# Denominators' products at the end of every fourth unit

## What was changed

In units with s % 4 = 2, TensorE leaves the denominators' products out of their place behind the context, and issues them at the end of the unit, behind the transposes of the context and the piece. All other units keep their order; no wait, buffer or operand is changed.

```diff
                         context(bb, bb % 2, u)
-                        denominators(bb, u)
+                        if s % GROUP != 2:
+                            denominators(bb, u)
                     if s % GROUP != 3 and lagged(b, s, 7):
                         transpose_ctx(*before(b, s, 7))
...
                     if s % GROUP == 3 and lagged(b, s, 7):
                         transpose_ctx(*before(b, s, 7))
+                    if s % GROUP == 2 and lagged(b, s, 2):
+                        denominators(bb, u)
```

## What the kernel has to compute

```python
q, k, v = (split_heads(x @ W.T + b) for W, b in ...)          # 4 heads of 32
scores = einsum('bhnd,bhjcd->bhnjc', q, kc) / sqrt(32)         # j: 8 blocks of 128 keys
scores = where(mask == 0, -10, clip(scores, -10, 10))
attn = softmax(scores, axis=-1)                                # over each block alone
ctx = einsum('bhnjc,bhjcd->bhnd', attn, vc)
out = layernorm(ctx @ Wo.T + bo + x) * gamma + beta
...
out = sum over the top 2 of 8 experts of w_e * (gelu(y @ W1[e] + b1[e]) @ W2[e] + b2[e])
```

## Baseline

| | |
|---|---|
| median of three runs | 961.42 us |
| profiled execution: its own time / its span | 960.51 us / 958.4 us |
| TensorE (PE) busy | 843.1 us, 88% |
| VectorE (DVE) busy | 724.5 us, 76% |
| ScalarE (ACT) busy | 635.3 us, 66% |
| GpSimd (POOL) busy | 604.9 us, 63% |
| ps_d products, L434 | 133.8 us in 1024 instructions, 16.0 us idle before them |

### Profiler output for the unedited kernel

The page is one execution under the profiler, slowest core; times in us unless marked ns, Lnnn a source line. Parts: engine busy times, 40 slices in busy tenths (PEclk is TensorE's granted clock), DMA queues, the critical chain, the costliest instruction groups (busy, mean ns, idle before and its releaser), DMA issues. The chain is left out here.

```text
span 958.4 us, 22623 instructions
## 1 busy us (share of the span) xinstructions
PE 843.1 (88%) x6326; PEld 564.2 (59%) x6326; DVE 724.5 (76%) x1901; ACT 635.3 (66%) x1298; POOL 604.9 (63%) x613
## 2 busy tenths in 40 slices
PE   4599999999999999999999999320999999899996
PEld 1245444544445444445445444220999999899996
DVE  4878888888888888888987997424667776566764
ACT  4497879779779779779779667020656565456653
POOL 4415547478788678788778677675555554455554
PEclk9799999999999999999999999555999999899999
DMA  9574234134234234244134103514554332333340
GB/s 286 141 161 97 62 71 109 43 101 124 64 104 121 65 102 121 66 107 120 40 105 127 35 31 95 176 54 117 132 129 112 108 104 69 106 103 107 95 114 25
DMA packets 94166, 97.06 MB, mean 101 GB/s; under 512 B 18751, under 2 KB 69578, under 8 KB 94048
## 3 DMA queue, kind: packets, MB, share of 16 engines
q1 hardware_dynamic: 82000, 70.63, 29.6%
q0 software_dynamic: 10176, 22.18, 7.1%
q10 hardware_dynamic: 1872, 2.82, 0.9%
HBM read 40.90 MB, written 25.98 MB: 70 GB/s over the span
## 5 line engine op out<-in xcount | busy, mean ns | idle before, releaser
L637 DVE SCALAR_TENSOR_TENSOR probs<-ps_s,cap 128x1024 f32<-128x1024 f32 x256 | 304.9, 1211 | 29.0 <-PE ps_s L415 28.4
L500 ACT ACTIVATE probs<-probs 128x1024 f32<-128x1024 f32 x256 | 258.2, 1052 | 16.6 <-DVE probs L637 15.7
L1168 ACT ACTIVATE hidT<-ps_h,b_now 128x128 f32<-128x128 f32 x568 | 162.0, 368 | 114.3 <-PE ps_h L1128 79.0
L923 POOL TENSOR_TENSOR ctx_n<-ctx_n,prod 128x512 f32<-128x512 f32 x112 | 144.2, 1287 | 78.2 <-DVE prod L659 77.6
L415 PE MATMUL ps_s<-q_stack,k_stack 128*128 128x512 f32 x512 | 158.5, 431 | 11.1 <-DMA k_stack<-ctx_n 5.9
L1128 PE MATMUL ps_h<-xT,w_now 128*128 128x128 f32 x1136 | 153.2, 279 | 4.2 <-DVE xT L1187 4.2
L1138 PE MATMUL ps_y<-probs,hidT 128*128 x1136 | 152.0, 277 | 0.1
L434 PE MATMUL ps_d<-probs,place 128*32 128x512 f32 x1024 | 133.8, 594 | 16.0 <-ACT den_sb L512 15.9
L1128 PEld LDWEIGHTS ps_h<-xT,w_now 128*128 128x128 f32 x1136 | 141.2, 196 | 4.4 <-DVE xT L1187 4.4
L506 ACT ACTIVATE ctx_sb<-ps_c 128x512 f32<-128x512 f32 x128 | 75.8, 592 | 101.1 <-PE ps_c L425 98.3
L1138 PEld LDWEIGHTS ps_y<-probs,hidT 128*128 128x128 f32 x1136 | 139.5, 194 | 0.6 <-issue 0.6
(11 more groups left out here) (144 smaller groups left out, 1034.0 us busy)
## 6 DMA issues: line engine op xcount, KB each, us to landing
q_stack<-part SPq DMA_DIRECT2D x256, 64.0 KB
k_stack<-part SPq DMA_DIRECT2D x224, 64.0 KB
rows<-sorted_scratch SPq DMA_DIRECT2D x71, 129.0 KB, 2.2
rows<-sorted_scratch SPq DMA_DIRECT2D x71, 65.0 KB, 1.9
rows<-mid_scratch SPq DMA_DIRECT2D x71, 64.0 KB
x_res<-x_dram SPq DMA_DIRECT2D x8, 512.0 KB
x_in<-x_dram SPq DMA_DIRECT2D x7, 512.0 KB, 4.1
probs<-adjT_dram ACTq DMA_DIRECT2D x4, 512.0 KB, 7.2
```

The lines of the kernel that those rows point to most:

```text
L500: act.activation(buf, buf, ACT.Exp).then_inc(probs_ready, 1)
L637: dve.scalar_tensor_tensor(out=probs[:, u % RING, 2 * hp:2 * hp + 2, :], in0=ps_s[hp][:, :, :], scalar=-CLIP, in1=c, op0=ALU.max, op1=ALU. ...
L923: pool.tensor_tensor(dst, dst, prod[:, u % 2, :, :], ALU.add).then_inc(summed, 1)
L1168: act.activation(hidT[:, n % 2, m, :], ps_h[n % 2][m // 2][:, m % 2 * P:m % 2 * P + P], ACT.Gelu, bias=b1_now[:, n % 4, m:m + 1]).then_inc ...
```

## Measured

The edit hardly moved the run time (+0.4%).

The changed kernel takes 965.1 us (median of 17 runs, 962.84 to 967.62) where the kernel before, run beside it, takes 961.59 us (17 runs). The ratio is 1.004, with a 95% interval of 1.003 to 1.0051: slower by about 4 us, where 1 to 2 us less were forecast. The profiled execution took 965.1 us, with a span of 963.0 us. Between 100 and 600 us the granted TensorE clock is 1.00 (the 2.4 GHz level) in both traces, so the clock is not the cause.

The account below looks back on a forecast made before the run. TensorE was taken to set the pace in the attention phase. A gain of 3.2 us in unit 14 against 1.4 us of switches gave 1 to 2 us less: 960.0 us, range 957.4 to 962.6 us.

Parts of the forecast that it names:

- the price of a switch: Attention phase: one more switch between column-tiled and full products in each of some 28 units, 0.05 us each, 1.4 us.
- the wait in units 2 and 6 is handed on: Units 2 and 6: the piece needs ScalarE's copy behind that of ps_d, so the wait moves and is not shortened.
- the gain of unit 14: Unit 14: its piece (yT) needs nothing so late, so the 0.45 us wait goes, seven times, 3.2 us.
- the way to a slower kernel: Switch costs 0.2 us, also in unit 10: 5.6 us against 3.2 us, 963.8 us; chance of slower by over 0.2% 0.09.

## Review

### Why the prediction was wrong

- **Main cause.** The rows know full products (128\*128: scores, transposes, output projection) and column-tiled ones (128\*32: context and denominators). TensorE's list got two more steps between the two kinds, one each way, in each of the changed units, about 0.3 us a unit, and in units 2 and 6 no saved wait stands against them. With the denominators moved in units 2 and 6 alone the kernel took 965.91 us against 960.68 us, the whole of the loss; with units 10 and 14 alone it took 961.15 us, no measurable change.
- **The step that failed: the price of a switch.** The prediction counted one more switch between the two kinds in each of 28 units and put it at 0.05 us, 1.4 us in all; no row or run shows that figure, and two steps, there and back, cost 0.32 us. With the denominators moved in units 0, 4, 8 and 12 instead, unit 8, in which TensorE waits for nothing, took 4.12 us in place of 3.80 us. With the transposes and the piece exchanged in the same units, both full products, it stayed at 3.80 us, so it is not the rearrangement as such. Nor is it that the denominators come late: with those of units 2, 6, 10 and 14 put beside the next unit's, so that no step is added, units 10 and 11 of the first batch, where nothing waits, took 8.97 us, against 8.95 us before and 9.30 us in the changed kernel. In unit 2 the forecast had the next scores 1.80 us behind the start of the output projection (0.81 + 0.99 us); they came after 2.05 us (1.06 + 0.99 us), as the column-tiled denominators follow the projection later than scores do. The projection itself also started 0.15 us behind the end of the copy it waited for, where the forecast put it at about that end.
- **Right: the wait in units 2 and 6 is handed on.** The prediction said that ScalarE copies the turned context (cT) or the turned input (xT) directly behind ps_d, so that the piece, which needs it, waits in the denominators' stead. The wait for ps_d fell from 15.9 to 0.5 us, and the pieces of units 2 and 6 waited 5.6 and 6.4 us. But it took these units to come out even; unit 2 came out 0.32 us longer (5.61 us for 5.29 us).
- **Right in kind, too high: the gain of unit 14.** Forecast was the wait of 0.45 us less the switch; measured were 0.23 us a batch for units 14 and 15 together, as the two steps cost more. The wait also stands in six batches and not in seven as forecast: 2.7 us in all, not 3.2 us.
- **Not foreseen, in favour: unit 10.** It pays 0.44 us, but unit 11 gives 0.41 us back, since its transposes of the denominators no longer wait for VectorE (0.25 us before). The prediction had named, as the way to a slower kernel, a switch of 0.2 us in all 28 units, unit 10 included, 963.8 us. The dear switch came true, at 0.32 us; that unit 10 pays for nothing did not.
- **The sum.** A middle batch changes by +0.34 (units 2, 3), +0.31 (6, 7), +0.02 (10, 11) and -0.23 us (14, 15): from 71.26 to 71.69 us. Six such batches of 0.43 us are 2.6 us. The first batch, where units 6, 10 and 14 show no wait for ps_d to save, pays 1.2 us (0.70 us of it in units 6 and 7, where q's product now waits 0.64 us), and the last some 0.1 us: 3.9 us, where the medians differ by 3.5 us. The sum is rough: the profiled execution of the kernel before has in one batch a wait of 1.34 us for VectorE in unit 3 that the changed kernel's has not, and it is not shown whether every execution has it.
- **What decides is the place, not the steps alone.** With the denominators ahead of the piece, and as many steps, the kernel took 955.88 us against 961.33 us: there the denominators do fill the wait for ScalarE's next copy.

The Trainium skill, TensorEngine Tiling (Array Packing), section Key Properties, states that changing the tiling mode drains TensorE. The runs agree as far as they go: with the denominators moved in units 0, 4, 8 and 12 the gaps grow at the steps between 128\*128 and 128\*32, by 0.32 us in unit 8 for two more steps, one each way, and behind full transposes the weights of column-tiled products are loaded 0.20 us later than those of full ones. The drain itself is not seen, since the ends of matmuls in the profile are modelled, and no run separates the tiling from what else tells the two kinds apart, such as the size of their weights (128x32 and 128x128 in the rows).

### What to carry to other kernels

Before a product is moved behind a wait, ask what the work that now stands first waits for: if the same engine delivers that next in its list, the wait only changes its name, and the moved product should be put into that gap and not behind it. Products of one tiling should stay together in TensorE's list, or their steps be counted with a price read from the gaps between starts, not from busy time. A cost put on TensorE is partly given back where it waits later on (with the denominators moved in units 0, 4, 8 and 12, 1.29 us of steps became 0.61 us a batch), so a total is read from whole batches.

### What was not expected of the hardware

- Two more steps between full and column-tiled products, one each way, cost 0.32 us in a unit without waits, with every instruction the same; the largest part, 0.18 us, lies at the step from full transposes to column-tiled products.
- A stall costs more than the idle time shown beside it. In unit 14 before, the row shows 0.45 us of idle time, but the denominators started 1.51 us after the context, where 0.88 us is usual: 0.63 us. In unit 2 before it was 1.00 us for 0.81 us shown.
- PE's busy time rose from 843.1 to 853.7 us with the same 6326 instructions; here a busier engine was not an engine with more work, nor a faster kernel.

The row of the context in unit 14 before, from which the 1.51 us are counted:

```profile
371.37 1.06 PE L425 MATMUL ps_c<-probs,v_sb 128*32 128x512 f32 x8
```
